# Rows of the second block's first layer taken transposed from the first block through DRAM, and its tables, masks and input weights prepared in the first block

## The chip, the cores and the metric

The kernel runs on one core of a Trainium2 chip, in one launch. The core has five engines that run side by side and meet only at semaphores: PE (TensorE: matrix products; PEld is its loading of the stationary operand), DVE (VectorE), ACT (ScalarE), POOL (GpSimd) and SP (SyncE, which here issues every transfer). Sixteen DMA engines carry the transfers. The metric is the device time of one execution in microseconds; the figure of a kernel is the median of its timed runs, and lower is better.

## The reference

The input x holds 8 sequences of 1024 rows of 256 numbers. What is computed is

```
xn = layernorm(x)
out = x + linear_attention(xn) + two_layers(xn)

linear_attention:  16 heads of 16; feature map (1, x/2, x*x terms) of q and k; causal running sums of
                   k (x) v and of k; y = q.kv / (q.k + eps); y @ Wo.T
layer (two of them, 8 heads of 64, window of 128 rows):
    h = shift_token(x)              # second half of the columns comes from the row before (0 at a sequence's start)
    q, k, v = split(h @ wqkv)       # k, q: l2norm, times a learnt scale, rotated by position (tables of cos and sin)
    x = x + softmax(q.k of this window and the one before, masked) @ v @ wo
    h = layernorm(shift_token(x)) * g + b
    x = x + (a * gelu(gate)) @ w2 + b2,   a, gate = split(h @ w1 + b1)
```

## The kernel before, in words

The program has two blocks, one after the other, and every engine has a hand-written order of instructions in each. All engines meet at the end of a block.

The first block (`taylor_block`) does the layernorm and the linear attention, sequence by sequence (b = 0 to 7). Its *project* stage transposes the 8 row tiles of xn on PE (L541), ACT copies them to `xnT` (L439), PE makes values (L549) and queries and keys (L559) from `xnT`. Each of the 8 blocks of queries and keys is split into three bfloat16 parts (ACT L461, DVE L350, ACT L465, POOL L271) in the tile `parts`, one slot for each block; SP stores the parts to DRAM (L205) and loads them back by head groups as `qkT` (L214). Its *attention* stage runs over 4 groups of heads of 9 steps each: PE makes scores from `qkT` (L628), ACT squares them (L520), DVE masks the diagonal (L383), PE multiplies by the values (L645). Between these, DVE does the statistics and the normalisation of the next sequence (L298 to L313) and inverts the denominators, which go through two small transfers (L185, DVE L319, L189). SP stores xn (L193) and, at the end of a sequence, the attention's output `ao` (L197). The last store of `ao` is awaited by SP before the block ends (L61). One transfer, `wqkv` of 3 MB, is already made here for the second block (L233, after the first sequence's heads).

The second block (`transformer_block`) runs the two layers as a software pipeline. Four threads (two streams of four sequences each, times two layers) take turns; one slot of the pipeline is one row tile of one layer. In a slot each engine works on up to five steps of different threads: `nxt` (the one about to begin), `cur` (projections, rotation, scores), `att` (softmax, times values), `nrm` (residual, shift and layernorm) and `ffn`. There are 128 steps, 64 of the first layer (l = 0) and 64 of the second.

PE's order in a slot: projection of k, then a wait for `hnT` of the step in `ffn` (DVE L1144), projection of q (all L1335), the gated unit's products (L1439, L1444), projection of v, transposes of probabilities (L1378, L1382), down projection (L1451), transposes of k and q (L1340), attention times values (L1397, L1407), scores (L1360, L1367), then for `nxt` two transposes of its input rows (`x_T`, L1327 and L1328, from `xin` for the first layer and from `xmid` for the second), transposes of the normalised rows (L1423) and the output projection (L1416). ACT copies the transposed rows to `hT` (L1217) and sets hT's first column, the row before, from its last one times a factor of the mask (L1214: 0 at a sequence's start). DVE copies the mask of the tile for each step (`set_mask`, L1050); after PE's scores it masks them and takes the maxima (L1091, L1098), and then copies `hnT` (L1144).

At the second block's start SP loads the input rows, the two copies of the position tables (`rot`), the scales, the masks (8 tiles of 257 columns) and the identity (L957), and then the weights of the layers (L959). POOL sets the start values of kT, vw, x1, xsh, hT (L970 to L978). PE, ACT and DVE wait for the first five transfers and the start values; DVE multiplies the tables by the scales (L1040, 16 instructions), and ACT and POOL wait for that too. POOL waits for all the weights before its first step, PE and DVE before slot 2, ACT before slot 3 (`run`).

Of the kernel before, what the change touches and what calls it, by code (L numbers as in the profile page):

```python
# [58 lines left out]
def taylor_block(nc, B, x, wqk, wv, wo, ident, causal, earlier, eps_rows, keep_rows, later, xn_d, attn_d, parts_d):  # L59

    with ExitStack() as ctx:  # L61
# [12 lines left out]
        id_s = sb("t_id", [P, P])  # L74
# [8 lines left out]
        xnT = sb("xnT", [P, KC, SEQ])  # L83
# [6 lines left out]
        parts = sb("parts", [P, 8, 3, 512], BF16)  # L90
# [9 lines left out]
        ao = sb("ao", [P, TILES, DIM])  # L100
# [11 lines left out]
        xnT_ready = sem("xnT_ready")  # L112
        v_ps = sem("v_ps")
# [63 lines left out]
        def _(sp):  # L177
# [16 lines left out]

            def store_attn(b):
                sp.wait_ge(ao_ready, b * TILES + TILES)
                sp.dma_start(attn_d[b].rearrange("(t p) d -> p t d", p=P), ao[:, :, :]).then_inc(stored, 16)  # L197

            def store_parts(b, m):
# [5 lines left out]
                sp.dma_start(parts_d[a, :, row:row + P, col:col + 512].rearrange("s r n -> r s n"), parts[:, m, :, :])\  # L205
# [12 lines left out]
            def heads(b):  # L218
                for m in range(BLOCKS // 2):
# [12 lines left out]
            for dst, src in later:  # L232
                sp.dma_start(dst, src).then_inc(later_in, 16)  # L233
# [12 lines left out]
            sp.wait_ge(stored, 2 * 16 * B)  # L246
            sp.wait_ge(later_in, 16 * len(later))

        @block.gpsimd
        def _(pool):  # L250
# [7 lines left out]
            for h in range(TH):  # L258
                one = ONE[h // GH % 2]
                g.memset(vals[:, :, h, one:one + 1], 1.0).then_inc(ones_set, 1)  # L260
                g.memset(bsum[:, h, one:one + 1], float(P)).then_inc(ones_set, 1)

# [4 lines left out]
            def split(b):  # L267

                for m in range(BLOCKS):
                    pool.wait_ge(mid, b * BLOCKS + m + 1)  # L270
                    g.tensor_tensor(parts[:, m, 2, :], rest[:, m % 2, :], parts[:, m, 1, :], ALU.subtract).then_inc(low, 1)  # L271
# [20 lines left out]
        def _(dve):  # L292
# [53 lines left out]
            def subtract_high(b, m):  # L346
# [3 lines left out]
                v.tensor_tensor(rest[:, m % 2, :], ps[:, block_bank(m), :], parts[:, m, 0, :], ALU.subtract).then_inc(rest_ready, 1)  # L350

            def project(b, last=None):
# [6 lines left out]
                v.reduce_sum(xsum[:, :, :], xnT[:, :, :].rearrange("p c (t n) -> p c t n", n=P), AX).then_inc(xsum_ready, 1)  # L359
# [7 lines left out]
            def attention(b, following):  # L367
# [19 lines left out]
                for g in range(GROUPS):  # L387
# [7 lines left out]
                    if following is not None:  # L395
# [19 lines left out]
                add_before(GROUPS - 1, 1)  # L415

# [15 lines left out]
        def _(act):  # L432
# [4 lines left out]
            def copy_xT(b, t):  # L437
                act.wait_ge(xnT_ps, b * TILES + t + 1)
                a.activation(xnT[:, :, t * P:(t + 1) * P], ps[:, 2 + t % 2, 0:KC * P].rearrange("p (c n) -> p c n", c=KC),  # L439
# [17 lines left out]
            def copy_high(b, m):  # L457
                if m % 4 == 0 and b >= 1:
                    act.wait_ge(parts_out[m // 4], 16 * (BLOCKS // 2) * b)
                act.wait_ge(qk_ps, b * BLOCKS + m + 1)  # L460
                a.activation(parts[:, m, 0, :], ps[:, block_bank(m), :], ACT.Copy).then_inc(high, 1)  # L461

            def copy_mid(b, m):
                act.wait_ge(rest_ready, b * BLOCKS + m + 1)
                a.activation(parts[:, m, 1, :], rest[:, m % 2, :], ACT.Copy).then_inc(mid, 1)  # L465
# [65 lines left out]
        def _(pe):  # L531
# [12 lines left out]
            def values(b, t):  # L544
# [3 lines left out]
                for c in range(KC):  # L548
                    last = mm(ps[:, 6 + t % 2, 0:TH * TD], xnT[:, c, t * P:(t + 1) * P], wv_s[:, c, :], start=(c == 0), stop=(c == KC - 1))  # L549
                last.then_inc(v_ps, 1)  # L550

            def heads(b, m):
# [5 lines left out]
                for c in range(KC):  # L558
                    last = mm(ps[:, block_bank(m), :], wqk_s[:, c, f:f + P], xnT[:, c, col:col + 512], start=(c == 0), stop=(c == KC - 1))  # L559
# [122 lines left out]
def transformer_block(nc, PAIRS, x, xn_d, attn_d, wqkv_s, wo, w1, b1, w2, ln, qk_scale, rotary, masks, ident, out):  # L682
# [6 lines left out]
    with ExitStack() as ctx:  # L689
# [23 lines left out]
        qks_s = sb("qks_s", [P, LAYERS, 2, 2, HD])  # L713
        id_s = sb("f_id", [P, P])
        rot = sb("rot", [P, TILES, LAYERS, 2, 2, HD])
# [872 lines left out]
```

## Time and profile before

| | |
|---|---|
| median of 3 timed runs | 3599.88 us (3598.36 to 3600.72) |
| the profiled execution: its time, and its span | 3599.92 us, 3597.9 us |
| PE busy | 3457.2 us, 96% of the span |
| ACT, DVE, POOL busy | 75%, 73%, 38% |
| mean granted clock of TensorE | 0.985 of full |
| what leads the chain that ended last | PE, 71% of the span |

The span is from the first to the last instruction; 2.02 us of the profiled execution lie around it. Busy shares are means over stages with different limits, so the argument goes by stage: the first block ends at 921 us, the second fills its pipeline until about 1058 us, and from there on its slots repeat. In the rows below, a row of a timeline has the start in us, the length in us, the engine, the line, the operation, output and inputs with their shapes, how many instructions are merged (x8), and in brackets the idle time before and what ended it. SPq is SP's issue of a transfer, not its landing.

### The profile page before, as it was taken

What the parts mean: (1) busy time and instruction counts of PE and PEld (TensorE: products, weight loads), DVE (VectorE), ACT (ScalarE), POOL (GpSimd) and SP (SyncE); (2) the same over time, 40 slices, a digit from 0 to 9 for tenths busy, and PEclk for the clock granted to TensorE, in tenths of its full rate; (3) what the DMA queues carried; (4) which work ended last, traced back from release to release, by engine and by line L of the source; (5) the groups of instructions that cost most, each with busy time, mean ns of one, the idle gap of its engine ahead of it and who ended that gap; (6) DMA issues with size and microseconds to landing.
All of it is one profiled execution on the core that took longest, in us unless ns stands there. A gap on an engine that the chain in (4) does not pass through costs nothing.

```text
span 3597.9 us, 88008 instructions
## 1 busy us (share of the span) xinstructions
PE 3457.2 (96%) x32736; PEld 2445.5 (68%) x32736; DVE 2624.0 (73%) x8128; ACT 2694.7 (75%) x5852; POOL 1368.6 (38%) x1191
## 2 busy tenths in 40 slices
PE   7999999999499999999999999999999999999997
PEld 3443344433368878888888788887878888888786
DVE  3565555654468888888888888878887888888874
ACT  6778877788267777777777777777777777777774
POOL 1221111221334444444444454444444444444442
PEclk9999999999799999999999999999999999999998
DMA  7655676545412222222222222222222222222210
GB/s 180 122 104 98 121 135 124 109 89 94 139 47 62 66 61 63 67 61 65 57 70 60 67 60 68 62 66 61 64 66 63 64 59 71 58 68 58 68 46 21
DMA packets 269210, 277.31 MB, mean 77 GB/s; under 512 B 38768, under 2 KB 202864, under 8 KB 268144
## 3 DMA queue, kind: packets, MB, share of 16 engines
q1 hardware_dynamic: 268784, 271.68, 31.9%
q8 instruction: 261, 4.28, 0.5%
q14 instruction: 165, 1.35, 0.1%
HBM read 97.23 MB, written 50.33 MB: 41 GB/s over the span
## 4 chain that ended last, share of the span: by engine, by line
PE 71%; issue 1%; DVE 1%; DMA 1%; POOL 1%; ACT 0%; SPq 0%; POOLq 0%; DVEq 0%; ACTq 0%
PE f_ps L1335 18%; PE f_ps L1439 16%; PE f_ps L1451 9%; PE f_ps L1416 6%; PE f_ps L1397 4%; PE f_ps L1360 3%; PE f_ps L1340 3%; PE f_ps L1378 3%; PE f_ps L1407 2%; PE f_ps L1367 2%; PE f_ps L1444 2%; PE f_ps L1382 2%; PE f_ps L1327 1%; PE f_ps L1423 1%; DMA w_s<-w_dram 1%
## 5 line engine op out<-in xcount | busy, mean ns | idle before, releaser
L997 POOL TENSOR_TENSOR turned<-qk,rot 128x256 f32<-128x256 f32 x512 | 438.6, 877 | 1308.2 <-ACT qk L1222 1289.2
L1335 PE MATMUL f_ps<-wqkv_s,hT 128*128 128x512 f32 x1536 | 704.8, 595 | 9.9 <-ACT hT L1217 6.0
L1439 PEld LDWEIGHTS f_ps<-hnT,w_s 128*128 128x128 f32 x5120 | 599.9, 194 | 70.9 <-issue 58.8
L1439 PE MATMUL f_ps<-hnT,w_s 128*128 128x128 f32 x5120 | 601.3, 277 | 10.4 <-DVE hnT L1144 10.4
L520 ACT ACTIVATE weights<-t_ps,four_s 128x1024 f32<-128x1024 f32 x576 | 579.9, 1303 | 6.8 <-PE t_ps L628 6.5
L1091 DVE CUSTOM_DVE_ANT_0 pr<-f_ps,mask 128x192 f32<-128x192 f32 x1024 | 326.6, 355 | 329.1 <-PE f_ps L1367 327.0
L1255 ACT ACTIVATE pr<-pr,nmax,rnorm 128x192 f32<-128x192 f32 x1024 | 544.5, 535 | 7.7 <-DVE nmax L1098 7.7
L1335 PEld LDWEIGHTS f_ps<-wqkv_s,hT 128*128 128x128 f32 x1536 | 281.2, 191 | 269.6 <-issue 187.9
L1108 DVE TENSOR_SCALAR pr<-pr,rsum 128x192 f32<-128x192 f32 x1024 | 441.2, 493 | 9.0
L383 DVE SCALAR_TENSOR_TENSOR weights<-weights,causal_s 128x512 f32<-128x512 f32 x192 | 164.0, 868 | 283.5 <-ACT weights L520 282.8
L1451 PE MATMUL f_ps<-w_s,act_u 128*128 128x256 f32 x1536 | 352.7, 379 | 0.0
L645 PE MATMUL t_ps<-weights,vals 128*32 128x512 f32 (+3 forms) x3072 | 308.9, 497 | 17.0 <-DVE weights L383 11.8
L628 PE MATMUL t_ps<-qkT 96*128 96x512 bf16 (+3 forms) x1536 | 308.7, 332 | 13.7 <-ACT weights L520 8.0
L1451 PEld LDWEIGHTS f_ps<-w_s,act_u 128*128 128x128 f32 x1536 | 281.9, 190 | 33.5 <-issue 0.5
L1004 POOL TENSOR_TENSOR rnorm<-ssq,f_mhalf 128x8 f32<-128x8 f32 x128 | 253.4, 1979 | 133.4 <-DVE ssq L1068 133.4
L1244 ACT ACTIVATE kT<-f_ps 128x512 f32<-128x512 f32 x128 | 76.4, 597 | 295.5 <-PE f_ps L1340 295.5
L628 PEld LDWEIGHTS t_ps<-qkT 96*128 96x128 bf16 x1536 | 111.8, 98 | 272.4 <-ACT weights L520 181.0
L1277 ACT ACTIVATE act_u<-f_ps,b_s 128x128 f32<-128x128 f32 x640 | 204.0, 364 | 117.9 <-PE f_ps L1444 89.8
L277 POOL TENSOR_TENSOR yT<-yT,den 128x1024 f32<-128x1024 f32 x24 | 62.7, 2614 | 538.5 <-DVE den L326 538.5
L1416 PE MATMUL f_ps<-fwo_s,oT 128*128 128x256 f32 x1024 | 242.7, 380 | 1.9 <-ACT oT L1268 1.8
L1154 DVE SCALAR_TENSOR_TENSOR act_u<-f_ps,b_s,act_u 128x128 f32<-128x128 f32 (+1 forms) x768 | 209.0, 340 | 22.2 <-ACT act_u L1277 17.2
L1011 POOL TENSOR_TENSOR rnorm<-ssq,f_mhalf 128x8 f32<-128x8 f32 x128 | 209.0, 1633 | 0.2 <-DVE ssq L1068 0.2
(122 smaller groups left out, 6424.5 us busy)
## 6 DMA issues: line engine op xcount, KB each, us to landing
vw<-vw SPq DMA_DIRECT2D x628, 128.0 KB, 2.5
qkT<-parts_dram SPq DMA_DIRECT2D x384, 128.0 KB, 5.7
kT<-kT SPq DMA_DIRECT2D x124, 256.0 KB, 2.6
parts_dram<-parts SPq DMA_DIRECT2D x64, 384.0 KB, 2.7
xs<-x_dram SPq DMA_DIRECT2D x8, 1024.0 KB, 7.9
xn_dram<-xn SPq DMA_DIRECT2D x8, 1024.0 KB, 5.4
attn_dram<-ao SPq DMA_DIRECT2D x8, 1024.0 KB, 11.0
xin<-xn_dram SPq DMA_DIRECT2D x64, 128.0 KB, 2.2
```

What stands on the lines that cost most here:

```text
L520: a.activation(weights[:, w:w + 2, :], ps[:, bank:bank + 2, :], ACT.Square, bias=four_s[:, :]).then_inc(squared, 1)
L628: last = mm(ps[:, unit_bank(n) + k, o:o + 512 - c], qkT[g % 2][:, 1, h, j * P:(j + 1) * P], qkT[g % 2][:, 0, h, half * 512 + c:(half + 1) ...
L645: last = mm(ps[h * VP:(h + 1) * VP, half, c:512], vals[:, j, g * GH + h, :], weights[:, GH * (i % RING) + h, o:o + 512 - c], start=(j == 0 ...
L997: g.tensor_tensor(turned[:, heads, f], qk[:, heads, z], sines, ALU.mult).then_inc(done, 1)
L1004: g.tensor_tensor(rnorm[:, HEADS:], ssq[:, HEADS:], mhalf[:, HEADS:], ALU.pow).then_inc(knorm_ready, 1)
L1091: last = v.tensor_tensor_reduce(out=chances(h), in0=ps[:, SCORES[p], k * 256:k * 256 + BAND], in1=mask[s][l][:, HALF - k * HALF:HALF - k * ...
L1108: last = v.tensor_scalar_mul(chances(h), chances(h), rsum[:, h:h + 1])
L1255: last = a.activation(chances(h), chances(h), ACT.Exp, bias=nmax[:, h:h + 1], scale=rnorm[:, h:h + 1], accum_out=psum[:, h:h + 1])
L1335: last = mm(ps[:, b, :], rows, wqkv_s[:, l, c, i * INNER:(i + 1) * INNER], start=(c == 0), stop=(c == KC - 1))
L1416: last = mm(ps[:, WO, 0:DIM], oT[:, c, :], wo_s[:, l, c, :], start=(c == 0), stop=(c == INNER // P - 1))
L1439: last = mm(ps[:, UP[j // 2], o:o + P], w1_s[:, l, c, half * FULL + j * P:half * FULL + j * P + P], hnT[:, c, :], start=(c == 0), stop=(c ...
L1451: last = mm(ps[:, DOWN, 0:DIM], act_u[:, j, :], w2_s[:, l, j, :], start=(j == 0), stop=(j == FB - 1))
```

## The change

Five things are changed.

1. The first block stores `xnT` of each sequence to DRAM (`xnT_d`, one more zero column in front, so that rows of 1025 numbers stand there), with one transfer of 1 MB for each sequence, issued ahead of the parts. The second block loads hT of the first layer from there, two transfers of 128 x 128 for each step, one step of its thread ahead (`load_hT`, after `place_v` in the slot). The transposes of `xin`, ACT's copy and the edge column of the first layer are gone; the second layer keeps them. PE's projections of the first layer wait for the transfer, and for the k and q transposes of the step before.
2. `later` has five entries (wqkv, the two tables, the scales, the masks): one is issued after the store of `ao` of sequences 0 to 4. DVE multiplies tables by scales in the attention of sequences 5 and 6, in four portions of 4 instructions (`scale_tables`).
3. The masks shrink to two tiles (first tile of a sequence, others), which DVE and ACT read directly (`mask_of`); `set_mask` is gone.
4. The last store of `ao` has a semaphore of its own, awaited only before the last sequence's residual rows are loaded; the identity is kept from the first block; the start values cover only what is read before it is written, and single waits (`edges_zero`, `zeroed`, `wo_in`, `ln_in`, `rest_in` at slot 3) replace the common ones.
5. To make room, `parts` has 6 slots instead of 8; ACT's copy of block 6 waits for the stores of blocks 0 to 3.

The core of the diff:

```diff
+            def store_xnT(b):
+                sp.wait_ge(xnT_ready, b * TILES + TILES)
+                sp.dma_start(xnT_d[b].rearrange("c p t -> p c t"), xnT[:, :, :]).then_inc(xnT_stored, 16)
...
-            for dst, src in later:
-                sp.dma_start(dst, src).then_inc(later_in, 16)
...
                 store_attn(b)
-            sp.wait_ge(stored, 2 * 16 * B)
-            sp.wait_ge(later_in, 16 * len(later))
+                if b < len(later):
+                    sp.dma_start(*later[b]).then_inc(later_in, 16)
+            sp.wait_ge(stored, 16 * (2 * B - 1))
+            sp.wait_ge(xnT_stored, 16 * B)
...
+                        if g % 2 and b >= len(later):
+                            scale_tables((b - len(later)) * 2 + g // 2)
...
+                if m == PARTS:
+                    act.wait_ge(parts_out[0], 16 * (BLOCKS // 2) * (b + 1))
...
+            def load_hT(s, it):
+                t = it % TILES * P
+                rows = xnT_d[s * PAIRS + it // TILES]
+                sp.dma_start(hT[s][0][:, 0:P], rows[1, :, t:t + P]).then_inc(hT_in[s], 16)
+                sp.dma_start(hT[s][0][:, P + 1:2 * P + 1], rows[0, :, t + 1:t + 1 + P]).then_inc(hT_in[s], 16)
...
             for s in STREAMS:
+                load_hT(s, 0)
+            for s in STREAMS:
                 load_xn(s, 0)
-            for dst, src in first:
-                sp.dma_start(dst, src).then_inc(first_in, 16)
...
-            run(pool, slot, 0)
+            run(pool, slot)
...
-                if nxt:
-                    set_mask(nxt)
...
             def project(step, i, b, done):
                 n, s, l, it = step
-                pe.wait_ge(hT_ready, n + 1)
+                if l == 0:
+                    pe.wait_ge(hT_in[s], 32 * it + 32)
+                    if n:
+                        pe.wait_ge(kT_ready, n)
+                        pe.wait_ge(qT_ready, n)
+                else:
+                    pe.wait_ge(hT_ready, 2 * it + s + 1)
```

SP at the end of the first block and the start of the second, before (the names are the tiles and DRAM tensors of the program; f_rest_in counts the weights):

```order
L197 DMA attn_dram<-ao 128x8x256 [waits t_ao_ready]
L61 UNCONDITIONAL_BRANCH [waits t_later_in,t_stored]
L885 UNCONDITIONAL_BRANCH [waits barrier_Pool_Activation_PE_DVE_SP_release]
L891 DMA xin<-xn_dram 128x256 x2
L957 DMA rot<-rotary_dram 128x8x256 x2
L957 DMA qks_s<-scales_dram 128x512
L957 DMA masks_s<-masks_dram 128x2056
L957 DMA f_id<-ident_dram 128x128
L959 DMA fwo_s<-wo_dram 128x2048
```

The same place now:

```order
L202 DMA attn_dram<-ao 128x8x256 [waits t_ao_ready]
L62 UNCONDITIONAL_BRANCH [waits t_xnT_stored,t_stored]
L905 UNCONDITIONAL_BRANCH [waits barrier_Pool_Activation_PE_DVE_SP_release]
L916 DMA hT<-xnT_dram 128x128
L917 DMA hT<-xnT_dram 128x128
L916 DMA hT<-xnT_dram 128x128
L917 DMA hT<-xnT_dram 128x128
L911 DMA xin<-xn_dram 128x256 x2
L988 DMA fwo_s<-wo_dram 128x2048
```

Four small loads of hT have come to the front, and tables, scales, masks and identity have left.

PE around the end of a repeating slot whose `nxt` is a step of the first layer, and into the next slot, before:

```order
L1367 MATMUL f_ps<-kT,qT 64x64 x4
L1327 MATMUL f_ps<-f_id,xin 128x128 [waits f_xn_in1]
L1328 MATMUL f_ps<-f_id,xin 128x128
L1423 MATMUL f_ps<-f_id,hn 128x128 [waits f_hn_ready]
L1423 MATMUL f_ps<-f_id,hn 128x128
L1416 MATMUL f_ps<-fwo_s,oT 128x256 [waits f_oT_ready]
L1416 MATMUL f_ps<-fwo_s,oT 128x256 x3
L1335 MATMUL f_ps<-wqkv_s,hT 128x512 [waits f_hT_ready]
L1335 MATMUL f_ps<-wqkv_s,hT 128x512
L1335 MATMUL f_ps<-wqkv_s,hT 128x512 [waits f_hT_ready,f_hnT_ready]
```

The same place now:

```order
L1396 MATMUL f_ps<-kT,qT 64x64 x4
L1454 MATMUL f_ps<-id_s,hn 128x128 [waits f_hn_ready]
L1454 MATMUL f_ps<-id_s,hn 128x128
L1447 MATMUL f_ps<-fwo_s,oT 128x256 [waits f_oT_ready]
L1447 MATMUL f_ps<-fwo_s,oT 128x256 x3
L1362 MATMUL f_ps<-wqkv_s,hT 128x512 [waits f_qT_ready,f_kT_ready,f_hT_in1]
L1362 MATMUL f_ps<-wqkv_s,hT 128x512
L1362 MATMUL f_ps<-wqkv_s,hT 128x512 [waits f_kT_ready,f_qT_ready,f_hT_in1,f_hnT_ready]
```

The two transposes are gone, and the projections of q carry four waits instead of two.

## Rows read from the trace of the kernel before

**Rows 1.** Windows of the repeating slots: length, engines' busy time, PEclk, DMA share, GB/s.

```profile
1200.00:2000.00 800.00, 800.00 (x8366) 644.52 (x8366) 657.68 (x2219) 610.27 (x1507) 365.96 (x320) 1.00 0.24 63
```

**Rows 2.** Timeline, from the first block to the second.

```profile
915.85 0.38 SPq L197 DMA_DIRECT2D attn_dram<-ao  x1
...
921.11 0.82 SPq L891 DMA_DIRECT2D xin<-xn_dram  x2
...
934.75 5.46 DVE L1040 TENSOR_TENSOR rot<-rot,qks_s 128x256 f32<-128x256 f32 x16 [20.53 <-DMA f_id<-ident_dram]
...
941.69 5.14 PE L1335 MATMUL f_ps<-wqkv_s,hT 128*128 128x512 f32 x8 [5.98 <-ACT hT L1217]
...
945.15 0.60 ACT L1222 ACTIVATE qk<-f_ps 128x512 f32<-128x512 f32 x1 [3.51 <-PE f_ps L1335]
...
947.96 3.42 POOL L997 TENSOR_TENSOR turned<-qk,rot 128x256 f32<-128x256 f32 x4 [13.00 <-DMA w_s<-w_dram]
...
953.09 0.69 DVE L1081 TENSOR_TENSOR qk<-qk,rnorm 128x512 f32<-128x512 f32 x1 [2.29 <-POOL rnorm L1004]
```

**Rows 3.** Transfers there: a window; issues of 915 to 950 us (KB, us to landing).

```profile
918.00:920.00 2.00, 0.00 (x0) 0.00 (x0) 0.00 (x0) 0.00 (x0) 0.00 (x0) 0.50 0.95 317
...
attn_dram<-ao SPq DMA_DIRECT2D x1, 1024.0 KB, 4.8
```

**Rows 4.** Timeline of PE over one repeating slot.

```profile
1098.15 3.60 PE L1335 MATMUL f_ps<-wqkv_s,hT 128*128 128x512 f32 x8
...
1116.06 0.33 PE L1327 MATMUL f_ps<-f_id,xin 128*128 128x128 f32 x1
...
1116.34 0.38 PE L1423 MATMUL f_ps<-f_id,hn 128*128 128x128 f32 x2
...
1116.56 1.89 PE L1416 MATMUL f_ps<-fwo_s,oT 128*128 128x256 f32 x8
...
1118.29 3.60 PE L1335 MATMUL f_ps<-wqkv_s,hT 128*128 128x512 f32 x8
```

**Rows 5.** The wait for hnT: DVE, PEld; the sum over 1200 to 3000 us (total, times, longest).

```profile
1115.65 0.36 DVE L1091 CUSTOM_DVE_ANT_0 pr<-f_ps,mask 128x192 f32<-128x192 f32 x1 [2.53 <-PE f_ps L1367]
...
1118.93 0.72 DVE L1144 TENSOR_SCALAR hnT<-f_ps,ln_s 128x128 f32<-128x128 f32 x2
...
1119.71 0.49 PEld L1335 LDWEIGHTS f_ps<-wqkv_s,hT 128*128 128x128 f32 x2 [0.37 <-DVE hnT L1144]
...
PEld f_ps L1335 <- DVE hnT L1144: 35.8, 90, 0.7
```

**Rows 6.** Four projections, after a wait of PE's weight loads and without one.

```profile
947.52 1.98 PE L1335 MATMUL f_ps<-wqkv_s,hT 128*128 128x512 f32 x4 [0.69 <-ACT qk L1222]
...
1106.49 1.88 PE L1335 MATMUL f_ps<-wqkv_s,hT 128*128 128x512 f32 x4
```

**Rows 7.** SP's waits, the whole span: total, times, longest.

```profile
SPq L900 <- DVE x L1120: 304.8, 128, 4.5
```

**Rows 8.** First block, sequence 1, project stage: timeline; DMA in a window.

```profile
130.79 0.67 ACT L439 ACTIVATE xnT<-t_ps 128x256 f32<-128x256 f32 x2
...
137.69 4.84 SPq L205 DMA_DIRECT2D parts_dram<-parts  x4
...
144.80 5.48 SPq L214 DMA_DIRECT2D qkT<-parts_dram  x12
...
152.47 0.60 ACT L461 ACTIVATE parts<-t_ps 128x512 bf16<-128x512 f32 x1 [1.49 <-PE t_ps L559]
...
136.00:138.00 2.00, 2.00 (x6) 0.86 (x5) 0.87 (x2) 1.40 (x3) 1.16 (x1) 1.00 0.00 0
```

**Rows 9.** First block: end of traffic in sequence 1; DVE at its denominators.

```profile
188.00:190.00 2.00, 2.00 (x13) 0.39 (x12) 0.98 (x2) 2.00 (x3) 0.00 (x0) 1.00 0.30 33
...
190.23 0.34 DVE L319 RECIPROCAL den_flat<-den_flat 128x32 f32<-128x32 f32 x1
```

**Rows 10.** DVE in the attention of sequence 5, last group.

```profile
662.43 2.77 DVE L313 TENSOR_SCALAR xn<-xs,t_mv,t_rstd 128x256 f32<-128x256 f32 x2
```

More of the change, by code:

```diff
@@ L415, in attention, with scale_tables @@
                 add_before(GROUPS - 1, 1)
+            def scale_tables(quarter):
+                if quarter == 0:
+                    dve.wait_ge(later_in, 16 * len(later))
+                for t in range(2 * quarter, 2 * quarter + 2):
+                    for l in range(LAYERS):
+                        v.tensor_tensor(rot[:, t, l].rearrange("p a b d -> p (a b d)"), rot[:, t, l].rearrange("p a b d -> p (a b d)"),
+                                        qks_s[:, l].rearrange("p a b d -> p (a b d)"), ALU.mult)
             for t in range(TILES):
@@ L548, in values @@
                 for c in range(KC):
-                    last = mm(ps[:, 6 + t % 2, 0:TH * TD], xnT[:, c, t * P:(t + 1) * P], wv_s[:, c, :], start=(c == 0), stop=(c == KC - 1))
+                    last = mm(ps[:, 6 + t % 2, 0:TH * TD], xnT[:, c, 1 + t * P:1 + (t + 1) * P], wv_s[:, c, :], start=(c == 0), stop=(c == KC - 1))
                 last.then_inc(v_ps, 1)
@@ L558, in heads @@
                 for c in range(KC):
-                    last = mm(ps[:, block_bank(m), :], wqk_s[:, c, f:f + P], xnT[:, c, col:col + 512], start=(c == 0), stop=(c == KC - 1))
+                    last = mm(ps[:, block_bank(m), :], wqk_s[:, c, f:f + P], xnT[:, c, 1 + col:1 + col + 512], start=(c == 0), stop=(c == KC - 1))
                 last.then_inc(qk_ps, 1)
@@ L854, in step_of, with steps_at, run, mask_of @@
             return thread_step(j // 4, j % 4)
[L856 to L864 removed]
+        FIRST_FFN = 3
+        def steps_at(j):
+            return step_of(j + 1), step_of(j), step_of(j - 1), step_of(j - 2), step_of(j - 3)
+        def run(eng, slot):
+            for j in range(-1, SLOTS + 3):
+                if j == FIRST_FFN:
+                    eng.wait_ge(rest_in, REST_IN)
+                slot(*steps_at(j))
+        def mask_of(it):
+            return masks_s[:, min(it % TILES, 1), :]
         def some(count):
@@ L948, in slot @@
                     place_v(cur)
+                if cur and cur[2] == 0 and not last_tile(cur[3]):
+                    load_hT(cur[1], cur[3] + 1)
                 if ffn and ffn[2] == 1:
@@ L954, in _ @@
             for s in STREAMS:
+                load_hT(s, 0)
+            for s in STREAMS:
                 load_xn(s, 0)
-            for dst, src in first:
-                sp.dma_start(dst, src).then_inc(first_in, 16)
-            for dst, src in rest:
-                sp.dma_start(dst, src).then_inc(rest_in, 16)
+            sp.dma_start(wo_s[:, :, :, :], wo).then_inc(wo_in, 16)
+            sp.dma_start(ln_s[:, :, :, :], ln).then_inc(ln_in, 16)
+            sp.dma_start(b1_s[:, :, :, :], b1).then_inc(rest_in, 16)
+            sp.dma_start(w1_s[:, :, :, :], w1).then_inc(rest_in, 16)
+            sp.dma_start(w2_s[:, :, :, :], w2).then_inc(rest_in, 16)
             for s in STREAMS:
                 load_residual(s, 0)
-            sp.wait_ge(init, INIT)
-            run(sp, slot, 0)
+            for j in range(-1, SLOTS + 3):
+                slot(*steps_at(j))
             for s in STREAMS:
@@ L1200, in slot @@
                     copy_hnT(nrm)
-            run(dve, slot, 2)
+            run(dve, slot)
         @block.scalar
@@ L1310, in slot @@
                     copy_hT(nxt)
-            run(act, slot, 3)
+            run(act, slot)
         @block.tensor
@@ L1487, in slot @@
                     out_project(att)
-            run(pe, slot, 2)
+            run(pe, slot)
 def transformer_constants():
```

166 lines of the change are left out of this document (81 added, 85 removed).

## The prediction

> **What bounds the kernel now.** I read the busy shares by stage first, then the timeline where the first block hands over to the second, then one repeating slot on PE, and last the waits around it. In the repeating slots PE is busy for 800.00 of 800 us at the full clock [rows 1]: the second block is bound by PE's own work, and the projections of neighbouring slots begin at 1098.15 and 1118.29, 20.14 us apart [rows 4]. No other engine is above 83% there, so what is taken from ACT or DVE alone is worth nothing; a PE instruction is worth its pitch, as long as nothing else is late next. The hand-over is another matter: the last store of ao is issued at 915.85, the second block's first load at 921.11, the tables are multiplied from 934.75 to 940.21, and PE's first projection begins at 941.69 [rows 2]. PE has nothing to do for most of that time. The change works on both places.
>
> **The hand-over.** Before, the block's end waits for the store, which lands 4.8 us after its issue [rows 3], at 920.65; the first load follows 0.46 later. Now the end waits for nothing that is still under way, so SP starts the second block near 915.85 + 0.38 + 0.46 = 916.7. Its first four issues are those of hT, about 0.41 each (two took 0.82 [rows 2]), done by 918.3. The 16 engines are still full with the store then: 0.95 in the window from 918 to 920 [rows 3]. I let the loads of hT (64 KB each) land behind it, at 921.2, half a microsecond after the store. Then the first projection comes at 921.2 instead of 941.69, which is 20.5 us earlier. For the bounds: landing with the last issue (918.3) would give 23.4, and the store's whole 4.8 us counted from the second issue (917.5) gives 922.3, so 19.4. The Trainium skill (DMA: Bandwidth & Descriptors, section on queues, rings and completion order) says that on each DMA engine descriptors are consumed in ring order; by that rule hT lands behind the store, which is the value taken, and were it not so the gain would lie toward 23.4. Tables, scales, masks and identity, which set 934.75 before, are loaded tens of microseconds earlier, and the start values need not be complete until the first scores.
>
> **The first step.** POOL's rotation begins at 947.96, held by the weights (13.00 us of idle, ended by their landing), though the copy of k had ended at 945.15 + 0.60 = 945.75; DVE then waits 2.29 for POOL's norm at 953.09 [rows 2]. Now the weights are awaited at slot 3. POOL can begin when k is there, if its start values are done: about half as many elements, some 7.5 us from 916.7, so 924.2, against k at 921.2 + 4.06 = 925.3. Gain 2.0, at most the 2.2 of the wait, at least 0.
>
> **The repeating slots.** Of 64 first-layer steps, four begin while the pipeline fills, where PE waits for ACT or DVE anyway; 60 count. In such a slot the two transposes begin at 1116.06 and the next instruction at 1116.34, so 0.28; the pair behind them needs 1116.56 - 1116.34 = 0.22 [rows 4]. The 0.06 more is paid by whoever follows the scores, so what goes is 0.22. But the next slot has something that is nearly late. DVE starts on the scores at 1115.65, ends the copy of hnT at 1118.93 + 0.72 = 1119.65, and PE's weight load for the projection of q starts at 1119.71, having waited for it [rows 5]; this happened in all 90 slots of the window, 35.8 us in all. Four projections of k take 4 x 0.43 (the pitch is (3.60 - 1.88) / 4, [rows 4, 6]), so q's first product is due at 1118.29 + 1.72 = 1120.01. A load right ahead of its product costs 0.10 (four products take 1.98 behind a waiting load, 1.88 else, [rows 6]), at most half of the 0.49 of two, 0.25. So q cannot begin before 1119.81 to 1119.96. PE arrives 0.22 earlier but DVE does not, because its chain hangs on the scores, which are not moved. Of the 0.22 there remain 0.05 to 0.20 by the load alone, and less if the two more waits on q's projections, which stand behind the wait for hnT, take time. I take 0.10: 60 x 0.10 = 6.0 us. Ends: 0 (the waits eat it) and 60 x 0.22 = 13.2.
>
> Edits at nothing. The mask copy leaves DVE, but DVE waits 2.53 us for PE right behind it [rows 5]; its start cannot be earlier than the scores. ACT's two instructions for hT leave an engine that is busy for 76% of these slots [rows 1]. The two hT loads on SP, some 0.41 each, push keep_v and the next slot's shift; SP waits 304.8 / 128 = 2.4 us on average before that shift [rows 7], which covers 0.8, and hT itself is fetched three slots ahead. If the cover were gone, shift and layernorm would be later by at most 0.8 a step.
>
> **The first block.** The store of xnT can begin when the last copy ends, 130.79 + 0.67 = 131.46, and the first parts follow at 137.69; the DMA engines are empty in between (0.00 from 136 to 138) [rows 8]. A store of 1 MB lands in 4.8 [rows 3], so 6.2 us are enough: nothing. Six slots for the parts: block 6 is copied at 152.47 and the stores of blocks 0 to 3 have landed at 144.80 [rows 8]: 7.7 us of cover, nothing. wqkv now comes behind the store of ao in sequence 1. Traffic there ends near 188.6, and DVE takes the denominators at 190.23 [rows 9]; 3 MB at the 317 GB/s of [rows 3] are 9.9 us, so DVE could be late by up to 8.3. I take 1.0, nearer to nothing: the denominators are needed only at the group's end and the loads of the next heads stand ahead of them in the queue. The tables: 5.46 us for 16 [rows 2], 1.37 a portion; two portions stand beside idle time of DVE, two in front of the rows that took 2.77 for a pair [rows 10], where DVE has nothing left. From 0 to 2.7; I take 0.5. Together 1.5 lost, with ends 0 and 11.
>
> **Sum.** Against the profiled execution: 3599.92 - 20.5 - 2.0 - 6.0 + 1.5 = 3572.9, 3573 us. That execution lies 0.04 from the median 3599.88, so no more is to be corrected.
>
> **Rivals.**
> First, more is gained: the projection of q is not held, every one of the 60 slots gives 0.22, 13.2 instead of 6.0. For it: PE shows no idle time at all now [rows 1]. Against it: the weight load waits already. 3573 - 7 = 3566. Chance 0.17.
>
> Second, the start gives some of it back. Behind hT and xn come 6.3 MB of weights and rows, 20 us at 317 GB/s [rows 3], so until about 941; the small copies of v of the first steps queue behind them, and the first attention needs them. It starts about 944 if it moves with the rest. For it: everything goes through SP's one queue. Against it: 3 us to spare. If the loads run a third slower, it is 4 us late, and with nothing saved in the slots: 3573 + 4 + 6 = 3583. Chance 0.10.
>
> Third, slower than before: the store of xnT is late in every sequence. Its rows of 4100 bytes are long but begin off any boundary, the parts queue behind it, the heads are loaded behind the parts, and PE starts its scores on them. The price is what exceeds 6.2 us, eight times; it cancels the 27 us gained from 6.2 + 27 / 8 = 9.6 us on, twice the 4.8 [rows 3, 8]. At three times, 14.4, it costs 8 x 8.2 = 66, and the kernel takes 3639. For it: no row shows rows of this kind. Against it: only a doubling matters. The Trainium skill (DMA: Bandwidth & Descriptors, section on how a descriptor splits into AXI transactions) says that a descriptor off a 256-byte boundary fetches from the boundary below, so 18 transactions at most instead of 16 for such a row; an estimate from that page is 4.8 x 18 / 16 = 5.4 us, still below 6.2, so the rule speaks for a loss but not for one that shows. Chance 0.04.
>
> Fourth, no change to be told: reading the shared mask directly makes DVE slower, and since hnT is just in time, every slot pays. Eight masking instructions a slot; each longer by 0.04 (of 0.36 [rows 5]) makes hnT 0.32 later, of which the 0.10 of slack is taken off; over some 121 slots (two for each of the 60) that is 27 us, and the hand-over's gain is gone: 3600. For it: the mask's row now starts at an odd place. Against it: no reason seen for a tenth more. Chance 0.04.
>
> The forecast keeps 0.65, with its own range 3563 to 3582.
>
> **Range and chances.** About 0.2%, 7.2 us, is what a measurement of this kernel can tell from no change. Faster by more takes the forecast and the first two rivals, 0.92; within it 0.04; slower 0.04. The range 3559 to 3585 reaches over the first rival and to the second.
>
> **What would show it.** In the changed kernel's timeline the first projection should begin at 921 to 922, and POOL's rotation within half a microsecond of the copy of k. The pitch of two slots, 40.28 now, should be 40.1 to 40.25, with PE's weight load for q still waiting for hnT. The project stages of the first block should have their old length, with the first scores of sequences 1 to 7 not waiting for qkT. A first projection later than 925, a pair pitch above 40.28, or a first block longer by more than 5 us would prove me wrong.

## The result and the profile after

The changed kernel takes 3568.78 us (median of 4 runs, 3566.8 to 3570.21), the kernel before 3599.89 in the same runs: 0.9914 of it, 95% interval 0.9902 to 0.9927, so 31.1 us less. 3573 was predicted, with 3559 to 3585 as the range. Run again beside later experiments it took 3567.04 (3566.82 to 3567.82), ratio 0.991 (0.9895 to 0.9925).

The profiled execution of the changed kernel took 3566.8 us, span 3564.7, so 33.2 less span than before; it is the fastest of its four. Cut at the same landmarks in both traces, the 33.2 us lie here:

| stretch | before | after | measured | predicted |
|---|---|---|---|---|
| start to the last store of ao | 915.85 | 917.90 | +2.05 | +1.5 |
| that store to the first projection | 25.84 | 5.07 | -20.77 | -20.5 |
| first projection to unit_k | 11.40 | 11.09 | -0.31 | -2.0 |
| unit_k to the first regular slot | 104.78 | 104.10 | -0.68 | 0 |
| 120 regular slots | 2416.89 | 2405.86 | -11.03 | -6.0 |
| last regular slot to the end | 123.14 | 120.68 | -2.46 | 0 |
| sum | 3597.9 | 3564.7 | -33.20 | -27.0 |

The timeline of the hand-over after, which answers to [rows 2] (start, duration, engine, line; in brackets the idle time before it and what ended it):

```profile
917.90 0.38 SPq L202 DMA_DIRECT2D attn_dram<-ao  x1
918.79 0.35 SPq L916 DMA_DIRECT2D hT<-xnT_dram  x1
...
919.20 1.26 SPq L917 DMA_DIRECT2D hT<-xnT_dram  x1
...
922.97 6.12 PE L1362 MATMUL f_ps<-wqkv_s,hT 128*128 128x512 f32 x8 [5.52 <-DMA hT<-xnT_dram]
...
926.85 0.60 ACT L1245 ACTIVATE qk<-f_ps 128x512 f32<-128x512 f32 x1 [8.97 <-PE f_ps L1362]
...
927.61 1.94 POOL L1033 TENSOR_TENSOR turned<-qk,rot 128x256 f32<-128x256 f32 x2 [1.81 <-issue]
...
929.12 0.60 ACT L1245 ACTIVATE qk<-f_ps 128x512 f32<-128x512 f32 x1 [1.01 <-PE f_ps L1362]
...
929.89 1.92 POOL L1033 TENSOR_TENSOR turned<-qk,rot 128x256 f32<-128x256 f32 x2 [0.34 <-ACT qk L1245]
...
931.78 2.17 POOL L1040 TENSOR_TENSOR rnorm<-ssq,f_mhalf 128x8 f32<-128x8 f32 x1
...
934.06 0.69 DVE L1103 TENSOR_TENSOR qk<-qk,rnorm 128x512 f32<-128x512 f32 x1 [1.62 <-POOL rnorm L1040]
```

SP's first load follows the store by 0.89 us; PE then waits for hT alone, and tables, masks and weights appear in no bracket. POOL starts 0.16 after the copy of k ends (927.45), as foretold. But its four instructions on k and q were one run of 3.42 us in [rows 2] and are now two, with a wait for the copy of q between them, and the norm of k stands behind that. The norm of k before:

```profile
951.34 1.64 POOL L1004 TENSOR_TENSOR rnorm<-ssq,f_mhalf 128x8 f32<-128x8 f32 x1
```

A regular pair of slots after, on PE, which answers to [rows 4], and the weight loads and hnT of the second slot, which answer to [rows 5]:

```profile
1116.09 0.33 PE L1348 MATMUL f_ps<-id_s,xmid 128*128 128x128 f32 x1
...
1118.31 3.60 PE L1362 MATMUL f_ps<-wqkv_s,hT 128*128 128x512 f32 x8
...
1136.22 0.44 PE L1454 MATMUL f_ps<-id_s,hn 128*128 128x128 f32 x2
...
1138.22 3.62 PE L1362 MATMUL f_ps<-wqkv_s,hT 128*128 128x512 f32 x8
...
1139.08 0.72 DVE L1170 TENSOR_SCALAR hnT<-f_ps,ln_s 128x128 f32<-128x128 f32 x2
...
1139.86 0.30 PEld L1362 LDWEIGHTS f_ps<-wqkv_s,hT 128*128 128x128 f32 x2 [0.58 <-DVE hnT L1170]
```

The slot that ends without the two transposes lasts 1138.22 - 1118.31 = 19.91, the other 20.16; the pair 40.07, 0.20 less than 40.27. The weight load for q waits 0.58 instead of 0.37, and all that this costs the products is 3.62 instead of 3.60. Over the same window of 800 us the engines show, against [rows 1]:

```profile
1200.00:2000.00 800.00, 800.00 (x8436) 642.66 (x8436) 658.62 (x2193) 605.20 (x1475) 355.10 (x320) 1.00 0.26 67
```

PE is still busy without a break, ACT 5 us less; DMA traffic rose from 63 to 67 GB/s. The regular slots run between two projections, here in the kernel after and then in the kernel before:

```profile
1038.16 3.60 PE L1362 MATMUL f_ps<-wqkv_s,hT 128*128 128x512 f32 x8
...
3444.02 3.61 PE L1362 MATMUL f_ps<-wqkv_s,hT 128*128 128x512 f32 x8
```

```profile
1057.87 3.61 PE L1335 MATMUL f_ps<-wqkv_s,hT 128*128 128x512 f32 x8
...
3474.76 3.60 PE L1335 MATMUL f_ps<-wqkv_s,hT 128*128 128x512 f32 x8
```

60 x 0.20 would be 12.0; some slots of either execution are 0.15 to 0.4 longer than the rest, and the one after has more of them, so 11.03 is left.

The first block: the first xnT copies of sequences 1, 2, 5, 6 and 7 after, whose distances are the lengths of sequences; then DVE in sequence 5 (against [rows 10]) and at sequence 1's denominators (against [rows 9]):

```profile
126.60 0.66 ACT L461 ACTIVATE xnT<-t_ps 128x256 f32<-128x256 f32 x2 [2.94 <-PE t_ps L566]
...
236.52 0.66 ACT L461 ACTIVATE xnT<-t_ps 128x256 f32<-128x256 f32 x2 [2.94 <-PE t_ps L566]
...
566.26 0.66 ACT L461 ACTIVATE xnT<-t_ps 128x256 f32<-128x256 f32 x2 [2.94 <-PE t_ps L566]
...
676.67 0.66 ACT L461 ACTIVATE xnT<-t_ps 128x256 f32<-128x256 f32 x2 [2.94 <-PE t_ps L566]
...
787.07 0.66 ACT L461 ACTIVATE xnT<-t_ps 128x256 f32<-128x256 f32 x2 [2.94 <-PE t_ps L566]
...
662.36 3.60 DVE L434 TENSOR_TENSOR rot<-rot,qks_s 128x256 f32<-128x256 f32 x4
...
193.10 0.35 DVE L328 RECIPROCAL den_flat<-den_flat 128x32 f32<-128x32 f32 x1 [2.42 <-DMA den_flat<-yT]
```

The first copies of sequences 1 and 2 before:

```profile
126.25 0.66 ACT L439 ACTIVATE xnT<-t_ps 128x256 f32<-128x256 f32 x2 [2.88 <-PE t_ps L541]
...
236.06 0.66 ACT L439 ACTIVATE xnT<-t_ps 128x256 f32<-128x256 f32 x2 [2.88 <-PE t_ps L541]
```

A sequence takes 109.92 us, before 109.81; the two with the tables 110.41 and 110.40. The portion of the tables that stands in front of the normalisation took 3.60 us, and not the 1.37 that was worked out; the portion earlier in the same sequence took 1.42. The denominators of sequence 1 come 2.87 us later than before, behind wqkv (0.35 of it because the sequence begins later), yet that sequence is as long as the others.

### The profile page after: what moved, and what is told of

It reads as the page before. It is cut to its first block, busy times and chain, and to the rows that moved or that the text cites. A ratio compares the mean times of both kernels' runs of the same rounds, so it can differ in the third digit from the quotient of the medians.

```text
span 3564.7 us, 87646 instructions
## 1 busy us (share of the span) xinstructions
PE 3441.9 (97%) x32608; PEld 2425.4 (68%) x32608; DVE 2619.5 (73%) x8000; ACT 2667.9 (75%) x5724; POOL 1332.4 (37%) x1194
## 4 chain that ended last, share of the span: by engine, by line
PE 71%; issue 2%; DVE 1%; POOL 1%; ACT 0%; DMA 0%; SPq 0%; POOLq 0%; DVEq 0%; ACTq 0%
PE f_ps L1362 18%; PE f_ps L1470 16%; PE f_ps L1482 9%; PE f_ps L1447 6%; PE f_ps L1426 4%; PE f_ps L1367 3%; PE f_ps L1389 3%; PE f_ps L1407 3%; PE f_ps L1436 2%; PE f_ps L1396 2%; PE f_ps L1475 2%; PE f_ps L1411 2%; PE f_ps L1454 1%; PE f_ps L1348 0%; POOL turned L1033 0%
## 5 line engine op out<-in xcount | busy, mean ns | idle before, releaser
L1033 POOL TENSOR_TENSOR turned<-qk,rot 128x256 f32<-128x256 f32 x512 | 407.2, 816 | 1287.8 <-ACT qk L1245 1258.8
L1113 DVE CUSTOM_DVE_ANT_0 pr<-f_ps,masks_s 128x192 f32<-128x192 f32 x1024 | 326.3, 355 | 355.2 <-PE f_ps L1396 353.2
L1040 POOL TENSOR_TENSOR rnorm<-ssq,f_mhalf 128x8 f32<-128x8 f32 x128 | 254.5, 1988 | 159.5 <-DVE ssq L1090 159.5
L1080 DVE TENSOR_TENSOR cosine<-qk,rot 128x512 f32<-128x512 f32 x256 | 208.9, 816 | 20.1 <-ACT qk L1245 19.9
L1180 DVE SCALAR_TENSOR_TENSOR act_u<-f_ps,b_s,act_u 128x128 f32<-128x128 f32 (+1 forms) x768 | 208.8, 340 | 17.7 <-ACT act_u L1302 13.5
```

Source lines behind the costliest of these rows:

```text
L1033: g.tensor_tensor(turned[:, heads, f], qk[:, heads, z], sines, ALU.mult).then_inc(done, 1)
L1040: g.tensor_tensor(rnorm[:, HEADS:], ssq[:, HEADS:], mhalf[:, HEADS:], ALU.pow).then_inc(knorm_ready, 1)
L1113: last = v.tensor_tensor_reduce(out=chances(h), in0=ps[:, SCORES[p], k * 256:k * 256 + BAND], in1=mask_of(it)[:, HALF - k * HALF:HALF - k ...
```

## The experiments

All times are medians of 4 to 11 runs; the edits are given in short, partly in words. The changed kernel took 3567.0 to 3568.8 and the kernel before 3598.5 to 3599.2 beside them. Executions of one kernel differ by 1 to 7 us here, so where a microsecond is asked for, the trace answers, not the time.

**Transposes back (x_back).**

```
-  (loads of hT from xnT_dram)
+  l == 0: PE transposes xin[s] into XT; ACT copies the edge and 2 x 128 columns to hT
```

> The changed kernel with one part undone: the first layer's transposed rows are made again by two PE transposes out of xin and two ACT copies; everything else of the change stays. Theory (the slots gained 0.20 a pair, since the projection of q was hardly held by hnT): the pair pitch goes from 40.07 back to 40.27, 60 x 0.20 = 12 us, and the start loses 1 to 2 us for the transposes and copies ahead of the first projection: about 13 to 14 us slower than the changed kernel, 3582. By the size that the prediction took (0.10 a pair) it would be 6 plus 1 to 2: 3576. Rival (the pitch comes from the mask copy that left DVE, not from the transposes): pitch stays 40.07, 3570.

Measured: 3581.0 us (ratio to before 0.9949, 0.9936 to 0.9961), 12 to 14 above the changed kernel. Its pair pitch is 40.27 again, and the first projection comes 6.59 us after the last store of ao instead of 5.07. 60 x 0.20 + 1.5 = 13.5. Theory kept: the pitch is the transposes', and 0.20 is their size. The edit also puts ACT's copies back and takes the added waits out, but PE is busy for 800.00 of 800 us in this kernel as well, so that the pitch is PE's own work.

**A copy on DVE, ahead of the scores, behind them, and behind them in the kernel before (copy_early, copy_late, before_copy).**

```
+  if nxt: v.tensor_copy(spare, mask)      # copy_early: here
   for p in range(4): mask_scores(cur, p)
+  if nxt: v.tensor_copy(spare, mask)      # copy_late, before_copy: here
   copy_hnT(nrm)
```

> The changed kernel with one DVE copy of 257 columns (0.285 us in the kernel before) put back ahead of the scores in each slot, into a tile that nobody reads. Theory: DVE waits 2.7 us for the scores right behind it, so nothing changes: 3569, pitch 40.07. Rival: the mask copy's going is what shortened the pitch; then it returns to 40.27: +12, 3581.

Measured: 3570.46 us (3567.76 to 3573.61), pitch 40.07. The copy is covered; the mask copy's going gained nothing in the slots.

> The same copy, put between the last masked scores and the copy of hnT in each slot. Theory: hnT is just in time for the projection of q, so of 0.285 all but a few hundredths come out in every slot: 0.22 to 0.28 over 120 slots, 26 to 34 us slower: 3595 to 3603. Rival (the full gain of the transposes shows that hnT is not the limit, PE has slack there): under 5 us, 3573.

Measured: 3583.91 us, 15.1 above the 3568.78, pitch 40.28: neither the theory's 26 to 34 nor the rival's 5. The projections of two neighbouring slots, and the weight loads for q in them, show why:

```profile
1139.36 3.82 PE L1365 MATMUL f_ps<-wqkv_s,hT 128*128 128x512 f32 x8
...
1159.71 3.60 PE L1365 MATMUL f_ps<-wqkv_s,hT 128*128 128x512 f32 x8
...
1141.19 0.30 PEld L1365 LDWEIGHTS f_ps<-wqkv_s,hT 128*128 128x128 f32 x2 [0.78 <-DVE hnT L1171]
...
1161.33 0.30 PEld L1365 LDWEIGHTS f_ps<-wqkv_s,hT 128*128 128x128 f32 x2 [0.57 <-DVE hnT L1171]
```

The copy makes hnT about 0.20 later. Behind the transposes (1159.71) the projections still take 3.60: there q had 0.2 to spare. Without the transposes (1139.36) all of it comes out, 3.82. So 60 slots pay, not 120: 60 x 0.2 = 12. The 120 regular slots of this trace took 14.7 us more than the changed kernel's (2420.53 against 2405.86): 8 of the slots behind transposes paid too, with projections of 3.79 to 3.97.

> The kernel before with an extra DVE copy of 257 columns between the last masked scores and the copy of hnT in each slot, into a tile that nobody reads (hnT comes 0.20 later, as the trace of the same edit of the changed kernel showed). Theory: in the kernel before, where every slot still has its two transposes, q has about 0.2 us to spare, which is what the change used up: the pair pitch stays within 0.06 of 40.27, and the time within 3 us of 3599: 3599 to 3602. Rival (the prediction's working, 0.10 to spare): 0.10 lost in each of 120 slots, 12 us: 3611, pitch 40.47.

Measured: 3601.83 us beside 3598.74 of the kernel before, ratio 1.0007 (0.9998 to 1.0016); pitch 40.29, projections of 3.61 in about nine slots of ten (3.80 to 3.96 in 12 of the rest):

```profile
1138.52 3.61 PE L1338 MATMUL f_ps<-wqkv_s,hT 128*128 128x512 f32 x8
...
1158.67 3.61 PE L1338 MATMUL f_ps<-wqkv_s,hT 128*128 128x512 f32 x8
```

Theory kept for most slots: the kernel before had 0.2 us between hnT and the need for it. The 120 slots took 4.2 us more than before, mostly in the 12 long ones. The change took 0.22 from PE and used this slack up, to within 0.02.

**Waiting for the last store, and cutting it (wait_ao, ao_tiles).**

```
+  sp.wait_ge(last_stored, 16)             # wait_ao: at the first block's end
-  one store of ao, 1 MB                   # ao_tiles: last sequence
+  for t in range(8): wait for tile t of ao; store it (128 KB)
```

> The changed kernel with the block's end waiting for the last store of ao again. Theory: the store lands 4.6 us after its issue at 917.9, the second block starts 0.46 later, and two loads of hT (0.8 to issue, about 2 to land) follow, so the first projection comes near 925.8 to 926.8 instead of 922.97: 3 to 4 us slower, 3572.5. Rival: the loads of hT wait behind that store in any case, so that waiting for it costs only the issues: 1 us or less, 3569.5.

> The changed kernel with the last store of ao cut into eight, each sent when its tile is there. Theory (the loads of hT land behind the store of 1 MB): only 128 KB are then ahead of them, the first projection comes 2.5 to 3 us after the last store's issue instead of 5.1, and since POOL's start values end only some 8 us after the block's start, 1.5 to 2.2 us are gained: 3567. Rival (the loads do not wait for the store's traffic): still 5 us.

Measured: 3571.77 us (3566.71 to 3573.04) and 3565.81 us (3562.86 to 3569.65). The first block alone varies by 3.2 us from trace to trace with the same code (last store of ao at 915.12 to 918.30), so I compare from the second block's start. Store (where it shows), first load of hT and first projection, of wait_ao and then of ao_tiles:

```profile
915.33 0.38 SPq L202 DMA_DIRECT2D attn_dram<-ao  x1
920.26 0.34 SPq L917 DMA_DIRECT2D hT<-xnT_dram  x1
...
922.81 3.78 PE L1363 MATMUL f_ps<-wqkv_s,hT 128*128 128x512 f32 x4 [7.92 <-DMA hT<-xnT_dram]
```

```profile
915.55 0.33 SPq L921 DMA_DIRECT2D hT<-xnT_dram  x1
...
918.13 2.93 PE L1367 MATMUL f_ps<-wqkv_s,hT 128*128 128x512 f32 x3 [3.88 <-DMA hT<-xnT_dram]
```

From the first load to the projection it is 2.55 and 2.58 us where no megabyte is under way, and 922.97 - 918.79 = 4.18 in the changed kernel. So the store's traffic ahead of the loads costs them 1.6 us. Some 0.8 of it is already in SP's issue of the second load, 1.26 us behind the store and 0.42 to 0.43 in these two; how much of the rest is the queue's order and how much the sharing of the engines was not separated. The wait costs 7.48 instead of 5.07 us from the store on, 2.4, a little less than the 3 to 4 expected. In ao_tiles the last of the eight stores is issued at 914.71, so the projection comes 3.42 us after it: later than the 2.5 to 3 expected, but not the rival's 5. The medians (+3.0, -3.0 from 3568.78) agree in sign, but their ranges overlap with the changed kernel's.

**Norm of k first (k_norm_first).**

```
   turn(cur, 1, ...)                       # k
+  if n == 0: norm_k(cur)
   turn(cur, 0, ...)                       # q
-  norm_k(cur)
+  if n: norm_k(cur)
```

> The changed kernel with one order changed in the first step alone: POOL takes the norm of k ahead of the rotation of q. Theory (the first step gained only 0.3 of the 2.0 us because POOL's rotation of q, which waits for the copy of q, stands ahead of the norm of k): DVE's unit_k comes 1.5 us earlier after the first projection (from 11.1 to 9.6 us), and the time falls by 0.5 to 1.5: 3567.8. Rival (POOL is not what holds unit_k): still 11.1 us.

Measured: 3568.05 us (3564.87 to 3568.4), not told apart from the changed kernel. In the trace, PE, POOL and DVE:

```profile
920.21 5.26 PE L1365 MATMUL f_ps<-wqkv_s,hT 128*128 128x512 f32 x8 [5.54 <-DMA hT<-xnT_dram]
...
926.67 2.02 POOL L1040 TENSOR_TENSOR rnorm<-ssq,f_mhalf 128x8 f32<-128x8 f32 x1
...
928.80 1.13 DVE L1106 TENSOR_TENSOR qk<-qk,rnorm 128x512 f32<-128x512 f32 x1 [0.21 <-POOL rnorm L1040]
```

unit_k comes 8.59 us after the first projection instead of 11.09. Of the 2.5, 0.23 is an earlier copy of k (3.65 us after the first projection, 3.88 there; the eight projections took 5.26 us instead of 6.12, at a mean granted clock of 0.70 instead of 0.60), the other 2.3 the order: q's rotation was what held the norm of k.

**The tables in the last sequence (tables_last, tables_end).**

```
-  if g % 2 and b >= len(later): scale_tables((b - len(later)) * 2 + g // 2)
+  if following is None: scale_tables(g)
```

> The changed kernel with the four portions of the tables moved from sequences 5 and 6 to the last sequence, where DVE has no layernorm of a following one. Theory: in the trace of the changed kernel sequences 5 and 6 were each 0.6 us longer with two portions each, so 1.2 us come back and the last sequence stays as long as it was: 3567.6, which only the trace can tell, by the length of sequences 5 and 6. Rival: the 0.6 has nothing to do with the tables, and the sequences keep their length.

In tables_last the new line came to stand inside the branch for a following sequence, where it is never true: this kernel leaves the scaling of the tables out. It took 3566.72 us (3564.63 to 3570.32), and the sequences 5 and 6 were 109.91 and 109.92 long: the tables are what made them 110.41. Set right:

> The changed kernel with the four portions of the tables scaled in the last sequence instead of sequences 5 and 6. Theory: the tables are what makes these two 110.41 instead of 109.92 us, DVE has room for them in the last sequence, so both become 109.92, the last does not grow, and 1.0 us is gained: 3567.8. Rival: the last sequence takes the same 1.0 us more, and nothing is gained.

Measured: 3569.74 us (3569.22 to 3570.12). The trace shows what was expected, sequences 5 and 6 of 109.92 us and 129.89 from the last sequence's first copy to its store of ao (129.86 in the kernel before):

```profile
565.95 0.66 ACT L461 ACTIVATE xnT<-t_ps 128x256 f32<-128x256 f32 x2 [2.94 <-PE t_ps L566]
...
675.87 0.66 ACT L461 ACTIVATE xnT<-t_ps 128x256 f32<-128x256 f32 x2 [2.94 <-PE t_ps L566]
...
785.79 0.66 ACT L461 ACTIVATE xnT<-t_ps 128x256 f32<-128x256 f32 x2 [2.94 <-PE t_ps L566]
...
915.68 0.38 SPq L202 DMA_DIRECT2D attn_dram<-ao  x1
```

The time did not show the 1.0 us: beside the changed kernel's 3567.04 (3566.82 to 3567.82) it came out 2.7 slower, and the ranges do not overlap. In the profiled execution the drain, which the edit does not touch, was 3.4 longer, at a lower granted clock (last section); whether that was so in all four, and why, stays open. So the gain is shown in its place, and as a whole nothing was gained.

**All together (early_rows, early_rows_b).**

```
+  hT0 kept outside both blocks; its first rows loaded ahead of the last store of ao
+  last store in 8 parts; start values of stream 0 by DVE, of stream 1 by POOL
+  norm of k first in the first step; tables in the last sequence
```

> The three edits above together, with the first rows of hT loaded before the last store of ao, and half of POOL's start values set by DVE. Theory: the first projection begins 1.0 to 1.5 us after the last store's issue instead of 5.1, so 3.6 to 4.1 us, with 1.2 from the tables and 0.5 to 1.5 from the first step: 3562 to 3563.5. Rival (the first steps are held by something else, such as the weights' traffic or the clock): the first projection is early, but the pipeline is filled no earlier, and the time is 3567.

early_rows has the misplaced line of tables_last, so it too leaves the scaling of the tables out. It took 3563.47 us (3561.3 to 3564.24). With the line set right:

> The last store of ao in eight parts, the first rows of hT loaded ahead of it, half of POOL's start values set by DVE, the norm of k ahead of the rotation of q in the first step, the tables scaled in the last sequence. Theory: the gains add up, 4 us from an earlier first projection (1.0 to 1.3 us after the block's last instructions instead of 5.1 after the store), 0.5 to 1.5 from the first step, 1.0 from the tables: 3562.5 to 3563.5, the fastest of all. Rival (the portions of the tables in the last sequence delay the last tiles of ao, and the start waits): 3565 or more.

Measured: 3561.89 us (3560.6 to 3563.51), 0.9895 of the kernel before (0.9878 to 0.9911) and 5.2 us below the changed kernel's 3567.04 beside it, and a little better than expected: the fastest version. PE starts as soon as the second block's code runs, with no DMA in its bracket:

```profile
916.48 1.96 PE L1376 MATMUL f_ps<-wqkv_s,hT 128*128 128x512 f32 x4 [1.32 <-PEq L62]
```

**The changed kernel again (after_again).**

> The changed kernel as it is, beside the next two on the same chip. 3568.8 (3566.8 to 3570.2) is expected again, a pair pitch of 40.07 in its trace, sequences 2 to 4 of the first block of 109.92 and the two with the tables of 110.41.

Measured: 3567.04 us, pitch 40.07. Its sequences 2 to 4 took 109.91, 109.92 and 109.92, sequence 6 110.41; sequence 5 was 111.34, 0.93 above expectation, and sequence 1 was 110.79. Such a sequence, longer by some 0.9, stands in 9 of the 14 traces, at changing places (in the kernel before it is sequence 4, 110.71; in the changed kernel the last one, 130.83 us to the store of ao instead of 129.86). It goes with the granted clock, as the last section shows.

## Why the prediction was right, and where it was not

The time lay within the range, and the largest term, the store of ao to the first projection, was right to 0.3 us; that projection stands at 922.97 and not at 921 to 922, because the first block ends 2.05 later. Of the other terms two were mis-sized in opposite directions, the first step by 1.7 too much and the slots by 5.0 too little; that the sum came within 4.2 us of the median is in part luck.

- **The hand-over: right, by its own mechanism.** -20.77 against -20.5. That hT lands behind the store was the value taken. The store landed 4.6 us after its issue, at about 922.5, and the first load of hT 3.9 after its own, at 922.7; the pair of 2.55 and 4.18 us shows what that costs. The Trainium skill (DMA: Bandwidth & Descriptors, on queues, rings and completion order) states that each DMA engine consumes its descriptors in ring order. The trace agrees with it, by these two landings, but no run tells it from a mere sharing of the engines.
- **The first step: its cause right, its gain not.** The weights no longer hold POOL, which starts 0.16 us behind the copy of k instead of 2.21, so 2.05 sooner. But "Gain 2.0, at most the 2.2 of the wait" counted only the wait and not what stood behind it in POOL's row: rotation of q, then norm of k. Before, both rotations were ready when POOL was let go, at 947.96, and the norm followed them at once, at 951.34. Now q's rotation has to wait for a copy that ends at 929.72. From POOL's first rotation to the norm it is 4.17 us instead of 3.38, 0.79 lost; from there to unit_k 2.28 instead of 1.75, 0.53 lost (the norm took 2.17 us instead of 1.64; why was not tried). The copy of k itself came 0.42 later after the first projection: PE's mean granted clock over these eight products was 0.60, before 0.71, with a pause of more than 5 us ahead of them in either. So 2.05 - 0.79 - 0.53 - 0.42 = 0.31 was left. k_norm_first, which takes q's rotation out of this row, shows that part of the account.
- **The slots: mechanism right, size wrong.** "Of the 0.22 there remain 0.05 to 0.20 [...] I take 0.10": 0.20 remained. hnT does bound the gain, as copy_late shows (0.2 later, 0.2 longer), but a pair of loads delays its product by 0.10 and not by up to 0.25: in the changed kernel the load starts at 1139.86, and the product at 1138.22 + 1.72 + 0.02 = 1139.96. The lower end of the bound was the case, and the two added waits on q's projection cost at most the 0.02. So the pair pitch of 40.07 lies just below the 40.1 to 40.25 that was to show the forecast. The first rival, with all of the 0.22, was nearer in size; but its reason, that q is not held, is wrong from one step further on.
- **The wait in [rows 5] was read as nearer to the limit than it was.** PEld's 0.37 was put beside a slack of 0.10 to 0.25 that was worked out, not seen. In copy_late and before_copy PEld waits 0.57 with projections of 3.60 to 3.61, and in copy_late's other slots 0.78 with 3.82. The wait of a load shows how early PEld was free; whether PE is late shows in the products.
- **The first block: sum nearly right, parts not.** wqkv was given 1.0 and cost nothing, though DVE was late at the denominators by 2.87 of the 8.3 allowed: nobody needed them yet. The tables were given 0.5 and cost 2 x 0.49, with two portions of 1.42 us and two of 3.60 where 1.37 was taken for each. The remaining 0.11 for each sequence was given nothing; 0.06 of it is in ACT's wait for a sequence's first transposes (2.94, in the kernel before 2.88), the rest was not traced. Six times 0.11 and the tables, in sequences 1 to 6, are 1.64 of the 2.05. One sequence lengthened by 0.9 at a lower clock stands in either execution, and the two cancel; the other 0.35 lies in sequence 0, which varies by more than that with the same code.
- **The rivals.** The store of xnT issued at 131.84 was gone by 136 to 138 us (DMA share 0.01), and the parts left at 138.03 after the usual delay: not late. The eight stores landed 4.8 us after their issue (median), as that of ao did before, so the estimate of 5.4 for their rows did not show. The weights' traffic lasted until about 943, as the second rival had it, but no engine waited for the copies of v. The heads were not late either: PE's scores waited for qkT once, 5.8 us in sequence 0, as before (5.7). The masks cost DVE nothing: 0.36 and 0.35 an instruction as before.
- **The start and the drain as such** were given no term. -0.68 and -2.46 of the profiled execution lie there. The drain runs the same work as before, and both stretches vary by some 3 us between traces of one code (section below), so neither is shown to be the change's. Without them the profiled pair differs by 30.1, the medians by 31.1.

## What to carry to other kernels

Before a stall is booked as gained, read the whole queue behind the instruction that is let go: its next instruction may depend on something that was only ready because of the stall. A wait of PE's weight loads is no measure of what its products can still win; delay the operand by a known amount and look at the products' pitch. And a slack that is used up once is gone: here, by these numbers, a further 0.2 us taken from PE ahead of q in these slots would be lost unless hnT came earlier too (not tried).

## What the hardware did that was not expected

The drain at the end differs in length for the same code: 120.7 us from the last regular slot in the changed kernel and in its repetition, 124.1 in tables_end (3567.2 - 3443.08). The difference lies in products that run at half clock for part of their time. The last but one and the last series of 40 up-projections, in the changed kernel and then in tables_end:

```profile
3530.65 4.73 PE L1470 MATMUL f_ps<-hnT,w_s 128*128 128x128 f32 x40 [2.34 <-DVE hnT L1170]
3551.85 6.76 PE L1470 MATMUL f_ps<-hnT,w_s 128*128 128x128 f32 x40 [0.82 <-DVE hnT L1170]
```

```profile
3529.70 7.49 PE L1470 MATMUL f_ps<-hnT,w_s 128*128 128x128 f32 x40 [2.33 <-DVE hnT L1170]
3553.66 7.46 PE L1470 MATMUL f_ps<-hnT,w_s 128*128 128x128 f32 x40 [0.82 <-DVE hnT L1170]
```

And the windows of the first of these series in either (length, engines, granted clock, DMA share, GB/s):

```profile
3530.65:3535.40 4.75, 4.75 (x42) 4.75 (x43) 3.05 (x13) 3.70 (x11) 0.00 (x0) 1.00 0.02 5
```

```profile
3529.70:3537.20 7.50, 7.50 (x42) 7.50 (x43) 3.04 (x13) 3.71 (x11) 0.00 (x0) 0.61 0.01 3
```

The same 40 products, after the same wait of 2.3 us, ran at 1.00 (2.4 GHz) in one and at a mean of 0.61 (mostly 1.2 GHz) in the other. The start varies too: from the first projection to the first regular slot 115.19 us in the changed kernel, 118.01 in tables_last, with the same code of the second block; there the clock was 0.63 from 938.25 to 958.25 us in tables_last and 0.79 from 940 to 960 in the changed kernel.

The first block shows the same on a smaller scale. In sequences 1 to 6 and most of the last, up to about 895 us, the granted clock is 1.00 throughout in the five traces without a longer sequence, and in the other nine it falls for some 5 us in each longer one and nowhere else: 0.66 from 825 to 830 us in the changed kernel, 0.91 and 0.75 in the two stretches from 490 to 500 in the kernel before. PE had short pauses just ahead of it (busy for 3.86 of the 5 us from 820 to 825), but it has as many in tables_end, where the clock stays at 1.00; what decides stays open.

So a single trace of this kernel can be longer or shorter by 2 to 4 us with the clock, and a gain of one microsecond has to be shown where it arises.
